# Value products in front of a later row's scores, a second set of transposed probabilities, and output and residual a row later

## The diff under test

The transposed probabilities `pt` get two sets, used by row parity, and the copies into them wait for the value products of two rows before instead of one. On TensorE the value products of row i-1 move from the front of the step to directly ahead of the scores of row i+1; the third transposes of row i move from behind those scores to ahead of the value products, and the transposed sums of row i-1 follow the scores. The output product is that of row i-2. VectorE does the reciprocals and the copy of head 3 of row i-1 ahead of `bias_max` of head 0, and its gate and residual are those of row i-2; SyncE stores that row. The order on ScalarE and GpSimd stays.

```diff
--- before.py
+++ after.py
@@ -530,7 +530,7 @@
         tot = [sb(f"at_tot{s}", [P, WT, HEADS]) for s in range(2)]
         rec = [sb(f"at_rec{s}", [P, WT * HEADS]) for s in range(2)]
         rb = [sb(f"at_rb{s}", [P, WT * HEADS, DH]) for s in range(2)]
-        pt = [sb(f"at_pt{h}", [P, WT, N]) for h in range(HEADS)]
+        pt = [[sb(f"at_pt{s}{h}", [P, WT, N]) for h in range(HEADS)] for s in range(2)]
         g1 = sb("at_g1", [P, N])
         og = [sb(f"at_og{s}", [P, N]) for s in range(2)]
         x1 = [sb(f"at_x1{s}", [P, WT, C]) for s in range(2)]
@@ -607,13 +607,13 @@
                 if before(i, N - AHEAD - 2):
                     hold(sp, gv_done, i + (AHEAD + 1), sp_passed)
                     load(i + (AHEAD + 2), u + AHEAD + 2)
-                if u >= 1:
-                    hold(sp, x1_ready, i, sp_passed)
-                    store(i - 1, u - 1)
-                    if before(i, N - 1):
-                        residue(i + 1, u + 1)
-
-            run(sp, step, N + 1)
+                if u >= 2:
+                    hold(sp, x1_ready, i - 1, sp_passed)
+                    store(i - 2, u - 2)
+                    if before(i, N):
+                        residue(i, u)
+
+            run(sp, step, N + 2)
             for s in range(2):
                 sp.wait_ge(stored[s], N // 2 * STORES * 16)

@@ -673,7 +673,7 @@
                 for k in range(WT):
                     for h in range(HEADS):
                         lo = h * DH
-                        last = nc.tensor.matmul(or_ps[lo:lo + DH, 0, :], v[u % GVS][:, k, lo:lo + DH], pt[h][:, k, :],
+                        last = nc.tensor.matmul(or_ps[lo:lo + DH, 0, :], v[u % GVS][:, k, lo:lo + DH], pt[u % 2][h][:, k, :],
                                                 start=(k == 0), stop=(k == WT - 1), tile_position=(0, lo))
                 last.then_inc(o_done, 1)

@@ -700,27 +700,27 @@

             def step(i, u, t):
                 here = before(i, N)
-                if u >= 1:
+                if u >= 1 and before(i, N + 1):
                     transposes(i - 1, u - 1, 3)
                 if before(i, N - AHEAD):
                     project_qk(i + AHEAD, u + AHEAD)
-                if u >= 1:
-                    values(i - 1, u - 1)
-                    sums(i - 1, u - 1)
                 if here:
                     transposes(i, u, 0)
                 if before(i, N - AHEAD):
                     project_gv(i + AHEAD, u + AHEAD)
+                if u >= 2:
+                    output(i - 2, u - 2)
                 if here:
                     transposes(i, u, 1)
-                if u >= 1:
-                    output(i - 1, u - 1)
+                    transposes(i, u, 2)
+                if u >= 1 and before(i, N + 1):
+                    values(i - 1, u - 1)
                 if before(i, N - 1):
                     scores(i + 1, u + 1)
-                if here:
-                    transposes(i, u, 2)
-
-            run(pe, step, N + 1)
+                if u >= 1 and before(i, N + 1):
+                    sums(i - 1, u - 1)
+
+            run(pe, step, N + 2)

         @block.vector
         def _(dve):
@@ -744,9 +744,9 @@

             def copy_pt(r, u, h):
                 dve.wait_ge(pt_done, r * HEADS + (h + 1))
-                if u >= 1:
-                    dve.wait_ge(o_done, r)
-                dve.tensor_copy(pt[h][:, :, :], pt_ps[h % 2][:, :, :]).then_inc(pt_odd, 1)
+                if u >= 2:
+                    dve.wait_ge(o_done, r - 1)
+                dve.tensor_copy(pt[u % 2][h][:, :, :], pt_ps[h % 2][:, :, :]).then_inc(pt_odd, 1)

             def reciprocals(r, u):
                 dve.wait_ge(p_ready, r * HEADS + HEADS)
@@ -781,26 +781,25 @@

             def step(i, u, t):
                 here = before(i, N)
-                if here:
-                    bias_max(i, u, 0)
-                if u >= 1:
+                if u >= 1 and before(i, N + 1):
                     reciprocals(i - 1, u - 1)
                     copy_pt(i - 1, u - 1, 3)
                 if here:
+                    bias_max(i, u, 0)
+                if u >= 2:
+                    gate(i - 2, u - 2)
+                if here:
                     bias_max(i, u, 1)
                     bias_max(i, u, 2)
-                if u >= 1:
-                    gate(i - 1, u - 1)
+                if u >= 2:
+                    residual(i - 2, u - 2)
                 if here:
                     bias_max(i, u, 3)
-                if u >= 1:
-                    residual(i - 1, u - 1)
-                if here:
                     copy_pt(i, u, 1)
                 if before(i, N - AHEAD):
                     value(i + AHEAD, u + AHEAD)

-            run(dve, step, N + 1)
+            run(dve, step, N + 2)

         @block.scalar
         def _(act):
@@ -829,9 +828,9 @@

             def copy_pt(r, u, h):
                 act.wait_ge(pt_done, r * HEADS + (h + 1))
-                if u >= 1:
-                    act.wait_ge(o_done, r)
-                act.activation(pt[h][:, :, :], pt_ps[h % 2][:, :, :], ACT.Copy).then_inc(pt_even, 1)
+                if u >= 2:
+                    act.wait_ge(o_done, r - 1)
+                act.activation(pt[u % 2][h][:, :, :], pt_ps[h % 2][:, :, :], ACT.Copy).then_inc(pt_even, 1)

             for r in range(AHEAD):
                 keep_qk(r, r)
```

## The program it belongs to

```python
zn = layer_norm(group_norm(x))                 # per token, 128 channels
q, k, v, g = zn @ Wq, zn @ Wk, zn @ Wv, zn @ Wg
bias = transpose(zn @ Wb) + NEG * (~mask)      # one for all rows, per head (256 x 256)
for i in range(256):                           # a row of the grid, 256 tokens
    for h in range(4):
        p = softmax(q[i, :, h] @ k[i, :, h].T / sqrt(32) + bias[h])
        o[i, :, h] = p @ v[i, :, h]
    x1[i] = x[i] + (sigmoid(g[i]) * o[i]) @ Wout
out = x1 + conv_layer(group_norm(x1))
```

## Baseline

| | |
|---|---|
| time, median of 3 runs | 3746.58 us (3745.19 to 3757.86) |
| the profiled execution: its time, its span | 3749.25 us, 3747.4 us |
| busy over the span: PE, DVE, ACT, POOL | 79%, 69%, 59%, 49% |
| 500 to 1500 us: PE, DVE, ACT, POOL busy | 938.9, 824.3, 800.0, 503.1 us of 1000 |
| granted TensorE clock, 1000 to 2000 us | 1.00 |
| value products: TensorE idle before them, all rows | 32.6 us, 31.8 of it ended by VectorE's copy |
| ScalarE's copies of transposes: idle before them | 187.6 us, 152.4 of it ended by the transposes |

### Profiler output for the unedited kernel

The page is one execution under the profiler, slowest core; times in us unless marked ns, Lnnn a source line. Parts: engine busy times, 40 slices in busy tenths (PEclk is TensorE's granted clock), DMA queues, the critical chain, the costliest instruction groups (busy, mean ns, idle before and its releaser), DMA issues. The chain is left out here.

```text
span 3747.4 us, 98846 instructions
## 1 busy us (share of the span) xinstructions
PE 2958.4 (79%) x28695; PEld 2540.6 (68%) x28695; DVE 2568.4 (69%) x8195; ACT 2211.7 (59%) x5951; POOL 1845.7 (49%) x1899
## 2 busy tenths in 40 slices
PE   0176667999999999999999999307999898935565
PEld 0166666777777777777777777206999898934555
DVE  6899996888888888888888888485555454511222
ACT  0133333888888888888888888303555455522222
POOL 0377774445555555444444445226667565303444
PEclk9999999999999999999999999758999899968899
DMA  7444442333333333333333333328475848366654
GB/s 286 149 148 144 143 138 85 72 78 78 78 78 77 78 78 78 78 78 78 78 78 78 78 78 78 102 55 149 126 186 128 157 132 165 89 228 248 249 190 187
DMA packets 660340, 457.26 MB, mean 122 GB/s; under 512 B 312231, under 2 KB 591034, under 8 KB 652843
## 3 DMA queue, kind: packets, MB, share of 16 engines
q1 hardware_dynamic: 644062, 354.44, 37.2%
q10 hardware_dynamic: 16128, 100.67, 7.0%
HBM read 271.28 MB, written 170.15 MB: 118 GB/s over the span
## 5 line engine op out<-in xcount | busy, mean ns | idle before, releaser
L826 ACT ACTIVATE at_p<-at_p,at_top 128x256 f32<-128x256 f32 x2048 | 1016.3, 500 | 13.6 <-DVE at_top L740 3.1
L1173 PE MATMUL cv_cp<-cv_tk,cv_xc 128*128 128x96 f16 (+1 forms) x4608 | 691.4, 259 | 98.6 <-DMA cv_xl<-cv_xc 70.7
L740 DVE CUSTOM_DVE_ANT_0 at_p<-at_s,nbias 128x256 f32<-128x256 f32 x2048 | 759.7, 418 | 1.6 <-PE at_s L648 1.2
L1173 PE MATMUL cv_cp<-cv_tk,cv_xl 128*128 128x36 f16 (+1 forms) x4608 | 622.5, 220 | 9.7 <-issue 9.7
L1173 PEld LDWEIGHTS cv_cp<-cv_tk,cv_xc 128*128 128x128 f16 x4608 | 549.3, 157 | 105.2 <-issue 104.1
L662 PE MATMUL at_ptp<-ident,at_p 128*128 128x128 f32 x4096 | 587.2, 276 | 2.3 <-ACT at_p L826 2.3
L866 POOL TENSOR_TENSOR at_rb<-at_rec,half 128x256 f32<-128x256 f32 x256 | 158.0, 617 | 861.9 <-DVE at_rec L755 861.9
L1173 PEld LDWEIGHTS cv_cp<-cv_tk,cv_xl 128*128 128x128 f16 x4608 | 564.8, 154 | 9.3 <-issue 6.3
L662 PEld LDWEIGHTS at_ptp<-ident,at_p 128*128 128x128 f32 x4096 | 458.7, 141 | 88.5 <-issue 84.2
L834 ACT ACTIVATE at_pt<-at_ptp 128x512 f32<-128x512 f32 x512 | 305.8, 597 | 187.6 <-PE at_ptp L662 152.4
L1149 POOL TENSOR_TENSOR cv_raw<-cv_raw,mean 128x1024 f32<-128x1024 f32 x80 | 240.6, 3007 | 345.6 <-DMA cv_raw<-x_halo 345.6
(11 more groups left out here) (148 smaller groups left out, 6197.1 us busy)
## 6 DMA issues: line engine op xcount, KB each, us to landing
cv_raw<-x_halo SPq DMA_DIRECT2D x80, 512.0 KB, 7.1
st_x<-in_x_dram SPq DMA_DIRECT2D x8, 4096.0 KB, 12.1
no_x<-in_x_dram SPq DMA_DIRECT2D x512, 64.0 KB
zn_transposed<-no_z ACTq DMA_DIRECT2D x64, 512.0 KB, 3.2
at_znt<-zn_transposed SPq DMA_DIRECT2D x256, 128.0 KB, 2.2
at_x<-in_x_dram SPq DMA_DIRECT2D x512, 64.0 KB
x_rows<-at_x SPq DMA_DIRECT2D x512, 64.0 KB
x_halo<-at_x SPq DMA_DIRECT2D x512, 64.0 KB
```

The costliest lines, as they stand in the source:

```text
L740: last = dve.tensor_tensor_reduce(out=probs[u % 2][:, h, j, :], in0=s_ps[h][:, j, :], in1=b["nbias"][:, j, h, :], scale=1.0, scalar=3.0e38 ...
L826: last = act.activation(row, row, ACT.Exp, scale=-1.0, bias=top[u % 2][:, j, h:h + 1], accum_out=tot[u % 2][:, j, h:h + 1])
L1173: last = nc.tensor.matmul(to, blocks, taps, start=last is None, stop=(high == 1 and arow == 2 and side == 1))
```

## On the chip

The kernel now needs 16.6% more time.

| | before | after |
|---|---|---|
| time, median | 3745.89 us (4 runs) | 4372.1 us (4 runs, 4358.22 to 4374.21) |
| ratio, 95% interval | | 1.166 (1.162 to 1.169) |
| rows in the attention stage from 800 to 2300 us | 223.3, 6.72 us each | 164, 9.15 us each |
| busy of 1000 us in that stage: PE, DVE, ACT | 982, 838, 884 | 746, 628, 643 |

The busy times are those from 1000 to 2000 us before and from 1500 to 2500 us after. The rows are counted from the score matmuls, 16 recorded for each row: 3572 before and 2624 after. 2.43 us more for each of 256 rows is 622 us, and the medians differ by 626. In the two traces the stage took 1725.8 us before and 2349.9 after, from the first scores to the start of the last residual, 624 more. So all of the loss lies in the attention stage.

The account below looks back on a forecast made before the run. TensorE set the pace before at 6.7 us a row; after, a closed loop of waits takes 9.4. The 2.7 us more over about 255 rows, 690 us, gave 4435 us, with 4270 to 4560 in 8 cases of 10.

Parts of the forecast that it names:

- the third transposes close a loop: Attention stage: third transposes need their third exponential and now precede the next row's scores; 2.7 us more a row.
- ScalarE's way from the first to the end of the third exponential: ScalarE, each row: from the start of head 0's exponential to the end of the third, forecast at 4.28 us.
- The other terms: Third transposes 0.55, value products 1.07, scores 1.15, sums 0.27, fourth transposes 0.55, their copy 0.69, masking to exponential 0.80 us.
- overlap and releases would cancel: Round the 9.36 us sum: overlap within the matmuls takes a little off, releases add about as much.
- What the change was said to save: TensorE: one switch between matmul shapes and the value products' short wait for VectorE's copy, perhaps 0.2 to 0.3 us a row.
- ScalarE and TensorE would each idle some 3 us a row: Attention stage after the change: both engines idle for some 3 us in each row.

## Looking back

### Why the prediction was right

**The main cause** is the order of the work, which closes a ring of waits round three engines: the third transposes of a row need its third exponential and stand ahead of the value products of the row before and the scores of the next row; behind those come the sums, the row's fourth transposes and VectorE's copy of them, and only then the masking and first exponential of the next row. In the changed kernel's trace the ring is 0.59 + 1.00 + 1.07 + 0.28 + 0.64 + 0.60 + 0.80 + 4.03 + 0.13 = 9.14 us, and a row takes 9.15 us against 6.72. Over 256 rows that is 622 of the 626 us measured. Rearranging the order alone, with the second set, the later output and the value products directly ahead of the scores all kept, took 597 us of it away (3775 us), so neither the second set nor the block of products is what costs.

**That the third transposes close a loop** was the core of the forecast. It held: moving them alone ahead of the scores, in the kernel before, took the row from 6.72 to 7.17 us and the time to 3863 us, 118 more.

**The size.** The forecast added up durations round the ring to 9.36 us and rounded up to 9.4; the ring measured 9.14. The term that was too large is ScalarE's way from the first to the end of the third exponential, 4.28 against 4.03 us. The row it was read from held a wait: before, ScalarE's copy of the first transposes could start only 2.70 us after the first exponential (1502.13), behind a full TensorE, and afterwards 2.48 us (1504.97 to 1507.45). First the row of before, then that of after:

```profile
1504.83 0.60 ACT L834 ACTIVATE at_pt<-at_ptp 128x512 f32<-128x512 f32 x1
```

```profile
1507.45 0.57 ACT L833 ACTIVATE at_pt<-at_ptp 128x512 f32<-128x512 f32 x1
```

The other terms were each off by 0.1 us or less against the distances from start to start, and came to 5.08 us where the trace has 5.11 with the release; that overlap and releases would cancel held. The row of before was taken as 6.7 us, its mean is 6.72. The forecast, 4435 us, was 63 us above the 4372 measured, inside the range of 4270 to 4560.

**What the change was said to save** was small: 0.2 to 0.3 us a row for one switch of matmul shape and the wait for the copy. The wait was 31.8 us in all, 0.12 us a row, and it went. Before, TensorE changed its matmul shape four times a row, into and out of the scores and into and out of the value products; afterwards three times. Of one such change the traces show 0.09 us: before, scores started 0.54 us after the output product, and after the change the transposes in that place started 0.45 us after it. The value products took 1.00 us to the start of what followed in both kernels, whether scores or sums. So wait and switch together came to about 0.21 us a row, and in a row that the ring sets they gain nothing. The Trainium skill says in "TensorEngine Tiling (Array Packing)", section Key Properties, that changing the tiling mode drains TensorE. The trace fits that: weight loads stood idle 0.41 us behind the value products in both kernels. Scores behind them or full products made no difference to it: 128x32 tiles followed by 32x128 tiles are a change as well, so putting the two tiled products side by side spares one of four changes and not two.

**That ScalarE and TensorE would each idle some 3 us a row** was right for ScalarE (3.3 us) and too much for TensorE: 254 us in 110 rows, 2.3 us. The Trainium skill says in "Perfetto Trace Analysis", section Roofline, that low use of both matmul and memory means a kernel bound by stalls and dependencies. The trace moved that way, though 75% isn't low: matmuls 98% busy at 78 GB/s before, 75% at 57 GB/s after.

**What the forecast didn't see** is that the loop it named was not the only one. Putting VectorE's masking of head 0 back ahead of the copy gave back 141 us alone (4231), putting the third transposes back behind the scores alone 54 (4318), both together 391 (3981). The single steps gave back so little because further loops of nearly the same length stood behind the first: 8.58 and 8.85 us in these two kernels. The longest of them ran through the output product: the value products of a row need the PSUM half that the residual of the row before reads, and with output and residual a row later both fall into one step, the residual shortly ahead of the value products that wait for it. In the kernel with both undone it reads 7.57 us a row. The gate ahead of the second masking (0.58 us of wait on ScalarE) and the third transposes behind the sums added to it. With all of these cut by order the kernel took 3775 us, 0.65% over the kernel before measured beside it. How these last 206 us divide among the three wasn't tested.

**Why even that order isn't faster.** Before, the value products and sums stood between the scores and the first transposes: 4.3 to 4.5 us passed there with TensorE nearly always at work (scores at 1506.48, first transposes at 1510.81), and from the scores' start the masking and the first exponential need 3.4 to 3.6 us.

```profile
1510.81 0.60 PE L662 MATMUL at_ptp<-ident,at_p 128*128 128x128 f32 x4
```

With the value products ahead of the scores only 3.25 us of work are left in the best order tried (3.55 us less a wait of 0.30), so the first transposes wait for the exponential, on average 0.24 us a row (34.5 us in 146 rows). That reading rests on the trace of that kernel; no run moved this one piece alone.

### What to carry to other kernels

Before moving a product, follow each thing that it passes or is passed by round the whole ring of engines, and sum the ring; a second buffer doesn't shorten a ring of order. Ask what the moved work used to cover: a product that sits between a producer and the consumer of the other engines' answer hides their time, and the same product ahead of the producer adds to it. When one step of such a ring is undone and little comes back, look for a second ring of nearly the same length before doubting the first.

### What the runs showed of the hardware

The granted clock stayed at 1.00, 2.4 GHz, from 1500 to 2500 us of the changed kernel, though TensorE was idle for a quarter of every row in waits of up to 1.8 us; none of the loss is the clock's. With the third transposes alone put back behind the scores, the value products started 0.35 us after the residual that released them had ended (1509.15 + 0.42 to 1509.92), where the transposes of the changed kernel started 0.13 us after the exponential that released them. The step from full tiles to 128x32 tiles may be some 0.1 us of that difference, which is an estimate: behind four transposes that had waited, value products started after 0.59 us and another full product after 0.49 (1499.99 to 1500.58 and 1506.20 to 1506.69 in the changed kernel). What the rest is, no run here shows.
